# Attention scores as two alternating 64-row tiles in a fused Perceiver block: one PSUM bank per pair of heads

## The chip, the cores and the metric

One NeuronCore of a Trainium2 chip runs the whole program. The metric is the device time of one execution in microseconds (us), as the median of several runs. Engines are named as in the profile: PE is TensorE (its matrix products), PEld its weight loads, DVE VectorE, ACT ScalarE, POOL GpSimd, SP the queue of the transfers.

## The reference, cut to what matters

The program computes a cross attention, a gated linear-attention layer and a spline layer, one behind the other. The change touches only the cross attention:

```
B, N, C = x.shape                  # 16, 64, 512
M, H = cond.shape[1], 16           # 256 keys, 16 heads
Dh = C // H                        # 32
q = qdq(x) @ qdq(wq).T + bq
k, v = split(cond @ wkv.T + bkv)
attn = softmax(einsum('bnhd,bmhd->bhnm', q, k) * Dh**-0.5)
o = einsum('bhnm,bmhd->bnhd', attn, v)
out = qdq(o) @ qdq(wp).T + bp
```

## The kernel before

The attention runs in U = 64 steps u, one for each batch b = u // 4 and group g = u % 4 of four heads. Products that need more than one pass's precision are made of three matmuls of a high and a low part each (`split3`, L143 to L147: low times high, high times low, high times high, added up in PSUM).

The queries of a step lie in `qd_h` and `qd_l`, 128 rows (four heads of 32 dimensions) by 2 x 128 columns. Half i of them belongs to the pair of heads 2i and 2i + 1; only rows 64i to 64i + 63 of that half are filled (64 columns for each head, on its own 32 rows), and the other rows are zeros (set once, L453 and L454; filled by `queries_high` and `queries_low`). So `scores(u)` (L542) multiplies half i by all 128 rows of the keys `k_h`, `k_l` and gets 128 x 256 scores, two heads by 64 queries on the partitions, 256 keys along the row. It has six loads of 128 x 128 weights and six matmuls with 256 columns, and both halves share one PSUM bank; `ps_s` holds two such banks, for even and odd u.

What a step u does, in the order of each engine's program:

- PE (L571 to L638): waits for both exponentials of step u - 1 and for the copy of the transposes of u - 2; four transposes of the probabilities of u - 1 into `ps_pt` (L582); `scores(u)`; the keys (`project_k`, 12 matmuls) and the values (`project_v`, 6 matmuls) of the next batch; the product of step u - 1 with the values (L604, called PV below), once DVE has copied the transposes to `pT`. In some steps follow products for the queries (`turn_x`, `project_q`), for a weight (`turn_weight`) or for the output projection (`turn_outputs`, `project_outputs`).
- DVE (L895 to L972): the copy `pT` (`turned_weights`, L848), the maximum of the scores of step u (`maximum`, L856), the low part of the keys (`key_lo`, L762), and then work that belongs to the quantised output projection and to the queries, spread over eight steps (u % 8): the normalised attention output `o_n` (L942) where u % 4 is 1, `outputs_scale` where u % 8 is 2, `outputs_steps` in 3 and 4, `x_scale` in 4, `outputs_turned` in 6, `outputs_projected` and `residual` in 7.
- ACT (L722 to L756): the two exponentials of step u (L736), the high part of the keys (`key_hi`, L653), copies of the values and of the context; in the last four steps also the high part of a quarter of the next layer's weights (L754), whose low part POOL makes (L485).

For the last batch there are no next keys and values. There the order is another: from u = 61 on `scores(u + 1)` follows the transposes, so that the scores stand one step ahead (L584 to L590; u = 60 makes those of 60 and of 61), and DVE takes the maximum before the copy of the transposes (L897 to L902):

```
if U - G < u < U - 1:
    scores(u + 1)
if u < U:
    if u <= U - G:
        scores(u)
    if u == U - G:
        scores(u + 1)
```

Of the kernel before, what the change touches and what calls it, by code (L numbers as in the profile page):

```python
# [16 lines left out]
ALU = mybir.AluOpType  # L17
ACT = mybir.ActivationFunctionType
X = mybir.AxisListType.X

P = 128
B, N, D = 16, 64, 512
M = 256
# [18 lines left out]
def block_program(nc, a, out):  # L42
# [214 lines left out]
    sums = sb(pa, "sums", [P, 2, 2, 8])  # L257
    rsum = sb(pa, "rsum", [P, 2, 8])
    pT = sb(pa, "pT", [P, 2, 2, 2 * P])
    ps_s = [ps(pa, f"ps_s{i}", [P, 2, M]) for i in range(2)]  # L260
    ps_pt = ps(pa, "ps_pt", [P, 2, 2, P])
    ps_k = ps(pa, "ps_k", [P, 512])
    ps_v = ps(pa, "ps_v", [P, D])
# [109 lines left out]
    with nc.Block() as block:  # L373
# [113 lines left out]
        @block.tensor  # L487
        def _(pe):
            m_bf = ps_m[:].bitcast(BF16)

            def turn_weight(n, dst):
                pe.wait_ge(s_code, n + 1)
                for c in range(KC):
                    ins = pe.transpose(dst[:, c * P:(c + 1) * P], w_code[:, n % 2, c * P:(c + 1) * P], identb[:])
                ins.then_inc(s_tp, 1)

            def spread(i, dst):

                pe.wait_ge(s_diag, KC * (i + 1))
                for c in range(KC):  # L500
                    ins = pe.matmul(dst[:, c * P:(c + 1) * P], ones[:], diag[:, c], start=True, stop=True)
                ins.then_inc(s_bc, 1)

            def turn_x(t):

                pe.wait_ge(s_xcode, 2 * t + 2)
                for c in range(KC):
                    pe.transpose(m_bf[:, c * P:(c + 1) * P], x_code[:, c * P:(c + 1) * P], identb[:])
                pe.matmul(ps_m[:, 2 * P:3 * P], ones[:], x_diag[:], start=True, stop=True).then_inc(s_xt, 1)

            def project_q(t):
                pe.wait_ge(s_xqT, 2 * t + 2)
                for g in range(G):
                    for c in range(KC):
                        ins = pe.matmul(ps_m[:, g * P:(g + 1) * P], wqT[:, c, g * P:(g + 1) * P],
                                        xqT[:, t % 2, c], start=(c == 0), stop=(c == KC - 1))
                ins.then_inc(s_qps, 1)

            def project_k(b, g):

                pe.wait_ge(s_csplit, b + 1)
                if G * b + g:
                    pe.wait_ge(s_klo, G * b + g)
                for c in range(KC):
                    w = slice(g * P, (g + 1) * P)
                    ins = split3(ps_k[:, 0:M], kw_h[:, c, w], kw_l[:, c, w], c_h[:, b % 2, c], c_l[:, b % 2, c],
                                 c == 0, c == KC - 1)
                ins.then_inc(s_kt, 1)

            def project_v(b, r, half):  # L530

                if half == 0 and 2 * b + r:
                    pe.wait_ge(s_vsb, 2 * b + r)
                w = slice(D, 2 * D)
                m = slice(r * P, (r + 1) * P)
                for c in range(2 * half, 2 * half + 2):
                    ins = split3(ps_v[:], c_h[:, b % 2, c, m], c_l[:, b % 2, c, m], kw_h[:, c, w], kw_l[:, c, w],
                                 c == 0, c == KC - 1)
                if half:
                    ins.then_inc(s_vps, 1)  # L540

            def scores(u):  # L542
                b, g = u // G, u % G
                pe.wait_ge(s_klo, u + 1)
                pe.wait_ge(s_qd, 4 * (b + 1))
                if u >= 2:
                    pe.wait_ge(s_exp, 2 * u - 2)
                for i in range(2):
                    ins = split3(ps_s[u % 2][:, i], qd_h[:, b % 2, g, i], qd_l[:, b % 2, g, i],
                                 k_h[:, b % 2, g], k_l[:, b % 2, g], True, True)  # L550
                ins.then_inc(s_s, 1)

            pe.wait_ge(s_ones, 2)
            pe.wait_ge(s_const, 32)
            def turn_q(n):
                turn_weight(n, ps_o[n // 2][:].bitcast(BF16)[:, n % 2 * D:(n % 2 + 1) * D])

            turn_x(0)
            for n in range(2):
                turn_q(n)  # L560
            pe.wait_ge(s_kwl, KC)
            for g in range(G):
                project_k(0, g)
                if g == G - 1:
                    pe.wait_ge(s_tpc, KC)
                    project_q(0)
                project_v(0, g // 2, g % 2)
                if 1 <= g < 3:
                    turn_q(g + 1)
            spread(0, ps_pt[:].rearrange("p c i n -> p (c i n)"))  # L570
            for u in range(END):  # L571
                b, g, t, step = u // G, u % G, u // 8, u % 8
                if 1 <= u <= U:

                    pe.wait_ge(s_exp, 2 * u)
                    if u >= 2:
                        pe.wait_ge(s_ptc, u - 1)
                    else:
                        pe.wait_ge(s_bcc, 1)
                    for c in range(2):  # L580
                        for i in range(2):
                            ins = pe.transpose(ps_pt[:, c, i], probs[:, (u - 1) % 3, i, c * P:(c + 1) * P], ident[:])  # L582
                    ins.then_inc(s_pt, 1)
                if U - G < u < U - 1:  # L584
                    scores(u + 1)
                if u < U:
                    if u <= U - G:
                        scores(u)
                    if u == U - G:
                        scores(u + 1)  # L590
                    if b + 1 < B:
                        project_k(b + 1, g)
                        project_v(b + 1, g // 2, g % 2)
                if 1 <= u <= U:

                    b1, g1 = (u - 1) // G, (u - 1) % G
                    pe.wait_ge(s_ptc, u)
                    pe.wait_ge(s_vsb, 2 * b1 + 2)
                    if g1 == 0 and b1 >= 2:
                        pe.wait_ge(s_on, b1 - 1)  # L600
                    for i in range(2):
                        w = slice(g1 * P + i * N, g1 * P + (i + 1) * N)
                        for c in range(2):
                            ins = pe.matmul(ps_o[b1 % 2][:, w], pT[:, (u - 1) % 2, c, i * P:(i + 1) * P],  # L604
                                            v_sb[:, b1 % 2, c, w], start=(c == 0), stop=(c == 1))
                    ins.then_inc(s_pv, 1)


                if u == SPREAD:
                    pe.wait_ge(s_tpc, KC + 1)  # L610
                    spread(1, ps_m)
                if t + 1 < T and step == 2:
                    if t == 0:
                        pe.wait_ge(s_qt, 1)
                    elif t == 1:
                        pe.wait_ge(s_tpc, 2 * KC)
                    else:
                        pe.wait_ge(s_wpt, t - 1)
                    turn_x(t + 1)
                if t + 1 < T and step == 3:  # L620
                    project_q(t + 1)
                if u in WP_TURN:
                    n = WP_TURN.index(u)
                    if n == 0:
                        pe.wait_ge(s_qt, 2)
                    elif n == 1:
                        pe.wait_ge(s_bcc, 2)
                    else:
                        pe.wait_ge(s_tpc, KC + n)
                    turn_weight(KC + n, m_bf)  # L630
                if 1 <= t <= T and step == 5:
                    if t + 1 < T:
                        pe.wait_ge(s_qt, t + 2)
                    else:
                        pe.wait_ge(s_wpt, t - 1)
                    turn_outputs(t - 1, ps_m)
                if 1 <= t <= T and step == 6:
                    project_outputs(t - 1, ps_m)  # L638

        @block.scalar  # L640
        def _(act):
# [80 lines left out]
            for u in range(U):  # L722
# [10 lines left out]
                if u >= 3:  # L733
                    act.wait_ge(s_pt, u - 2)
                for i in range(2):
                    nc.scalar.activation(probs[:, u % 3, i], ps_s[u % 2][:, i], ACT.Exp, bias=nmax[:, u % 2, i:i + 1],  # L736
                                         accum_out=sums[:, t % 2, b % 2, 2 * g + i:2 * g + i + 1]).then_inc(s_exp, 1)
                if b + 1 < B:
                    key_hi(b + 1, g)
# [19 lines left out]
        def _(v):  # L759
# [91 lines left out]
            def maximum(u):  # L851
                if u < U:
                    v.wait_ge(s_s, u + 1)
                    if u >= 2:
                        v.wait_ge(s_exp, 2 * u - 2)
                    v.tensor_reduce(nmax[:, u % 2], ps_s[u % 2][:], X, ALU.max, negate=True).then_inc(s_max, 1)  # L856

            v.memset(ones[:], 1.0).then_inc(s_ones, 1)
            v.wait_ge(s_x[0], 16)
# [900 lines left out]
```

## Time and profile before

| | us |
|---|---|
| median of 3 runs (lowest to highest) | 904.37 (903.15 to 906.12) |
| span of the profiled execution, first to last instruction | 900.9 |
| the part of it with the 64 steps | 74.5 to 452 |
| PE busy | 737.9 (82%) |
| PE weight loads busy | 628.7 (70%) |
| DVE busy | 637.4 (71%) |
| POOL busy | 412.3 (46%) |
| ACT busy | 306.4 (34%) |

The profile gives no time of the profiled execution but its span. A busy PE counts a matmul from its start to its modelled end; matmuls that follow each other overlap, so the distance of their starts tells what one costs.

### The profile page before, as it was taken

To read this page: it belongs to the slowest core of one execution; us is meant where nothing else is said; L and a number is where in the kernel's file an instruction comes from. 1 tells how busy PE (TensorE), PEld (TensorE's weight loads), DVE (VectorE), ACT (ScalarE), POOL (GpSimd) and SP (SyncE) were. 2 spreads that over 40 slices of the span, in tenths; PEclk is the share of its full clock that TensorE was granted. 3 is DMA by queue.
4 is the path that set the end of the run, shared out by engine and by line. 5 is a ranking of instruction groups with operands and counts; after the bars stand their busy time and mean duration, and the time that the engine had idled before them with its cause. 6 is when DMAs were issued, how large, how long until landed. Compare 5 with 4: busy or idle time off the path is not lost. (4 is left out here: it accounts for less than half of the span.)

```text
span 900.9 us, 11474 instructions
## 1 busy us (share of the span) xinstructions
PE 737.9 (82%) x4169; PEld 628.7 (70%) x4169; DVE 637.4 (71%) x1057; ACT 306.4 (34%) x710; POOL 412.3 (46%) x302
## 2 busy tenths in 40 slices
PE   0075888898989898999778898899999999999330
PEld 0064777797979897999656676688888788888220
DVE  7978777758685848675768998743443589664877
ACT  2124343444444443453513345322222233211111
POOL 4624364575757566632413334343344345344104
PEclk9998999999999899999869998999999999999655
DMA  8011000040000000000030001323322322300002
GB/s 310 0 69 49 1 24 25 24 162 26 25 25 24 24 25 24 1 2 1 1 140 1 1 1 63 106 71 105 105 73 103 105 70 104 107 1 0 1 0 94
DMA packets 10648, 47.15 MB, mean 52 GB/s; under 512 B 1824, under 2 KB 2144, under 8 KB 9952
## 3 DMA queue, kind: packets, MB, share of 16 engines
q1 hardware_dynamic: 10592, 46.42, 14.6%
q8 instruction: 34, 0.56, 0.3%
q14 instruction: 22, 0.18, 0.1%
HBM read 44.31 MB, written 2.10 MB: 52 GB/s over the span
## 5 line engine op out<-in xcount | busy, mean ns | idle before, releaser
L1051 POOL TENSOR_TENSOR parts<-raw,parts 128x1536 fp32r<-128x1536 f32 x32 | 114.7, 3585 | 145.8 <-ACT parts L1047 145.8
L736 ACT ACTIVATE probs<-ps_s,nmax 128x256 f32<-128x256 f32 x128 | 59.5, 469 | 179.2 <-DVE nmax L856 179.0
L145 PE MATMUL ps_qkv<-yT_h,parts 128*128 128x512 f32 x256 | 102.9, 402 | 3.7 <-PEq L1126 3.3
L146 PE MATMUL ps_qkv<-yT_l,parts 128*128 128x512 f32 x256 | 102.4, 400 | 0.0
L147 PE MATMUL ps_qkv<-yT_h,parts 128*128 128x512 f32 x256 | 102.3, 400 | 0.0
L604 PEld LDWEIGHTS ps_o<-v_sb,pT 128*128 128x128 f32 x512 | 69.4, 202 | 39.0 <-DVE pT L848 35.3
L604 PE MATMUL ps_o<-v_sb,pT 128*128 128x64 f32 x512 | 70.2, 283 | 28.0 <-DVE pT L848 28.0
L1452 DVE TENSOR_TENSOR hid<-ps_qkv,gate 128x512 f32<-128x512 f32 x32 | 22.1, 690 | 98.7 <-PE ps_qkv L147 96.2
L762 DVE SCALAR_TENSOR_TENSOR k_l<-ps_k,bk,k_h 128x256 fp32r<-128x256 f32 x64 | 31.0, 484 | 74.1 <-ACT k_h L653 74.0
L444 POOL TENSOR_TENSOR qd_l<-q_f,qd_h 32x256 fp32r<-32x256 f32 x56 | 42.6, 761 | 81.4 <-ACT qd_h L675 78.2
L145 PE MATMUL ps_k<-parts 128*128 128x256 f32 x256 | 75.1, 293 | 0.2
L146 PE MATMUL ps_k<-parts 128*128 128x256 f32 x256 | 74.7, 292 | 0.0
L147 PE MATMUL ps_k<-parts 128*128 128x256 f32 x256 | 74.7, 292 | 0.0
L1429 ACT ACTIVATE gate<-ps_qkv 128x512 f32<-128x512 f32 x32 | 19.0, 595 | 158.9 <-PE ps_qkv L147 158.8
L450 POOL TENSOR_TENSOR parts<-c_raw,parts 128x1024 fp32r<-128x1024 f32 x16 | 38.7, 2417 | 64.0 <-ACT parts L649 63.8
L848 DVE COPY pT<-ps_pt 128x512 f32<-128x512 f32 x64 | 44.1, 690 | 30.0 <-PE ps_pt L582 27.6
L145 PEld LDWEIGHTS ps_qkv<-yT_h,parts 128*128 128x128 f32 x256 | 48.9, 191 | 16.0 <-issue 3.6
L1456 DVE CAST hid_h<-hid 128x512 fp32r<-128x512 f32 x32 | 58.7, 1836 | 1.1
L147 PEld LDWEIGHTS ps_qkv<-yT_h,parts 128*128 128x128 f32 x256 | 48.8, 191 | 11.9
L146 PEld LDWEIGHTS ps_qkv<-yT_l,parts 128*128 128x128 f32 x256 | 48.9, 191 | 11.5
L145 PEld LDWEIGHTS ps_k<-parts 128*128 128x128 f32 x256 | 51.5, 201 | 0.6 <-issue 0.5
L146 PEld LDWEIGHTS ps_k<-parts 128*128 128x128 f32 x256 | 51.2, 200 | 0.0
(322 smaller groups left out, 2062.3 us busy)
## 6 DMA issues: line engine op xcount, KB each, us to landing
raw<-in_wffn SPq DMA_DIRECT2D x32, 768.0 KB, 4.3
c_raw<-in_ctxT SPq DMA_DIRECT2D x16, 512.0 KB, 3.3
raw<-in_wqkvT SPq DMA_DIRECT2D x1, 3072.0 KB, 11.5
raw<-in_wkvT SPq DMA_DIRECT2D x1, 2048.0 KB, 9.8
out<-raw SPq DMA_DIRECT2D x8, 256.0 KB, 2.2
x_sb<-in_x SPq DMA_DIRECT2D x1, 1536.0 KB, 14.6
raw<-in_wq SPq DMA_DIRECT2D x1, 1024.0 KB, 6.4
raw<-in_wp SPq DMA_DIRECT2D x1, 1024.0 KB, 4.7
```

Source lines behind the costliest of these rows:

```text
L145: nc.tensor.matmul(out_ap, ll, rh, start=start, stop=False)
L146: nc.tensor.matmul(out_ap, lh, rl, start=False, stop=False)
L147: return nc.tensor.matmul(out_ap, lh, rh, start=False, stop=stop)
L444: pool.tensor_tensor(qd_l[r, b % 2, :, j // 2, c], q_f[r, :, b % 2 * N:(b % 2 + 1) * N], f32(qd_h[r, b % 2, :, j // 2, c]), ALU.subtract). ...
L450: pool.tensor_tensor(c_l[:, b % 2], c_raw[:, b % 2], f32(c_h[:, b % 2]), ALU.subtract).then_inc(s_csplit, 1)
L604: ins = pe.matmul(ps_o[b1 % 2][:, w], pT[:, (u - 1) % 2, c, i * P:(i + 1) * P], v_sb[:, b1 % 2, c, w], start=(c == 0), stop=(c == 1))
L736: nc.scalar.activation(probs[:, u % 3, i], ps_s[u % 2][:, i], ACT.Exp, bias=nmax[:, u % 2, i:i + 1], accum_out=sums[:, t % 2, b % 2, 2 * g ...
L762: v.scalar_tensor_tensor(k_l[:, b % 2, g], ps_k[:, 0:M], bk[:, g:g + 1], f32(k_h[:, b % 2, g]), ALU.add, ALU.subtract).then_inc(s_klo, 1)
L848: v.tensor_copy(pT[:, (u - 1) % 2].rearrange("p c n -> p (c n)"), ps_pt[:].rearrange("p c i n -> p (c i n)")).then_inc(s_ptc, 1)
L1051: nc.gpsimd.tensor_tensor(f_l[:, n % NR], f_raw[:, n % NR], f32(f_h[:, n % NR]), ALU.subtract).then_inc(s_fl, 1)
L1452: v.tensor_tensor(hid[:], ps_u[n % 2][:], gate[:, n % 2], ALU.mult).then_inc(s_hid, 1)
L1456: v.tensor_copy(hid_h[:, n % 2], hid[:]).then_inc(s_hidh, 1)
```

## The change

`ps_s` becomes one tensor of two banks, one bank for each half i, with the first 256 of 512 columns used. Each half is multiplied on its own 64 rows alone: weights of 64 rows by 128 columns, keys of 64 rows. The three matmuls of a half stay in their order, but the halves alternate, so that each matmul uses the other half of the array's rows than the one before. There are six loads and six matmuls in a step as before. As a bank now holds one step, `scores(u)` waits for the exponentials of u - 1, and the last steps lose their order: `scores(u)` is made in step u throughout. The maximum reads 2 x 256 columns out of two banks in one instruction, and each exponential one bank.

```
-    ps_s = [ps(pa, f"ps_s{i}", [P, 2, M]) for i in range(2)]
+    ps_s = ps(pa, "ps_s", [P, 2, 512])
...
-                if u >= 2:
-                    pe.wait_ge(s_exp, 2 * u - 2)
-                for i in range(2):
-                    ins = split3(ps_s[u % 2][:, i], qd_h[:, b % 2, g, i], qd_l[:, b % 2, g, i],
-                                 k_h[:, b % 2, g], k_l[:, b % 2, g], True, True)
+                if u >= 1:
+                    pe.wait_ge(s_exp, 2 * u)
+                for n, (q, k) in enumerate(((qd_l, k_h), (qd_h, k_l), (qd_h, k_h))):
+                    for i in range(2):
+                        r = slice(64 * i, 64 * i + 64)
+                        ins = pe.matmul(ps_s[:, i, 0:M], q[r, b % 2, g, i], k[r, b % 2, g], start=(n == 0), stop=(n == 2))
                 ins.then_inc(s_s, 1)
...
-                if U - G < u < U - 1:
-                    scores(u + 1)
                 if u < U:
-                    if u <= U - G:
-                        scores(u)
-                    if u == U - G:
-                        scores(u + 1)
+                    scores(u)
...
-                    nc.scalar.activation(probs[:, u % 3, i], ps_s[u % 2][:, i], ACT.Exp, bias=nmax[:, u % 2, i:i + 1],
+                    nc.scalar.activation(probs[:, u % 3, i], ps_s[:, i, 0:M], ACT.Exp, bias=nmax[:, u % 2, i:i + 1],
...
-                    v.tensor_reduce(nmax[:, u % 2], ps_s[u % 2][:], X, ALU.max, negate=True).then_inc(s_max, 1)
+                    v.tensor_reduce(nmax[:, u % 2], ps_s[:, :, 0:M], X, ALU.max, negate=True).then_inc(s_max, 1)
```

## Rows read from the trace of the kernel before

**Rows 1.** Windows (start:end, length, busy time by engine, PE clock): stretches without PE idle

```profile
core 0: us, PE busy (x) PEld busy (x) DVE busy (x) ACT busy (x) POOL busy (x), PEclk, DMA share, GB/s
174.58:197.05 22.47, 22.47 (x158) 21.01 (x158) 12.75 (x25) 10.83 (x32) 15.08 (x17) 0.93 0.16 59
220.53:242.08 21.55, 21.55 (x160) 20.08 (x161) 13.13 (x26) 11.32 (x33) 15.04 (x17) 1.00 0.08 28
312.72:336.36 23.64, 23.64 (x162) 22.17 (x161) 12.74 (x26) 10.94 (x32) 15.13 (x17) 0.90 0.08 24
382.43:418.63 36.20, 36.20 (x284) 33.94 (x283) 23.85 (x48) 16.80 (x52) 9.82 (x10) 1.00 0.01 2
```

**Rows 2.** Windows of the stretches between them, in which PE has idle time

```profile
197.05:220.53 23.48, 20.42 (x161) 18.39 (x159) 19.25 (x35) 9.18 (x29) 15.32 (x14) 1.00 0.29 122
336.36:360.58 24.22, 21.49 (x162) 19.64 (x161) 19.66 (x37) 9.92 (x31) 15.32 (x14) 0.96 0.07 23
```

**Rows 3.** DVE's timeline (start us, us, ...) in the stretch from 197.05 on

```profile
197.05 0.69 DVE L856 TENSOR_REDUCE nmax<-ps_s 128x2 f32<-128x512 f32 x1
...
203.11 0.69 DVE L848 COPY pT<-ps_pt 128x512 f32<-128x512 f32 x1
```

**Rows 4.** Timeline of ACT and PE at the end of step 52

```profile
395.85 0.47 ACT L736 ACTIVATE probs<-ps_s,nmax 128x256 f32<-128x256 f32 x1
...
396.91 0.28 PE L582 MATMUL ps_pt<-ident,probs 128*128 128x128 f32 x1
```

**Rows 5.** Timeline of PE and its weight loads, the scores of step 17, full clock

```profile
190.87 0.60 PE L582 MATMUL ps_pt<-ident,probs 128*128 128x128 f32 x4
191.21 0.19 PEld L145 LDWEIGHTS ps_s<-k_h,qd_l 128*128 128x128 f32 x1
191.23 0.36 PE L145 MATMUL ps_s<-k_h,qd_l 128*128 128x256 f32 x1
191.32 0.19 PEld L146 LDWEIGHTS ps_s<-k_l,qd_h 128*128 128x128 f32 x1
191.44 0.28 PE L146 MATMUL ps_s<-k_l,qd_h 128*128 128x256 f32 x1
...
191.91 0.28 PE L147 MATMUL ps_s<-k_h,qd_h 128*128 128x256 f32 x1
...
192.03 0.28 PE L145 MATMUL ps_k<-parts 128*128 128x256 f32 x1
```

**Rows 6.** Windows: the only 64-row weight loads at close distance (L1656, 16 of them)

```profile
874.50:878.20 3.70, 3.57 (x16) 3.48 (x16) 0.04 (x2) 0.00 (x0) 0.00 (x0) 0.50 0.00 0
```

**Rows 7.** Timeline of the weight loads of 128 rows in a stretch at half clock

```profile
438.41 0.33 PEld L146 LDWEIGHTS ps_s<-k_l,qd_h 128*128 128x128 f32 x1
438.62 0.33 PEld L147 LDWEIGHTS ps_s<-k_h,qd_h 128*128 128x128 f32 x1
```

**Rows 8.** Timeline of the last steps: PE, DVE and ACT

```profile
436.88 0.46 ACT L736 ACTIVATE probs<-ps_s,nmax 128x256 f32<-128x256 f32 x1
437.10 0.68 DVE L856 TENSOR_REDUCE nmax<-ps_s 128x2 f32<-128x512 f32 x1
...
437.49 1.11 PE L582 MATMUL ps_pt<-ident,probs 128*128 128x128 f32 x4 [0.54 <-ACT probs L736]
438.26 0.56 PE L145 MATMUL ps_s<-k_h,qd_l 128*128 128x256 f32 x1
...
439.47 0.42 PE L147 MATMUL ps_s<-k_h,qd_h 128*128 128x256 f32 x1
...
439.69 1.80 PE L604 MATMUL ps_o<-v_sb,pT 128*128 128x64 f32 x8
440.46 0.69 DVE L856 TENSOR_REDUCE nmax<-ps_s 128x2 f32<-128x512 f32 x1
...
444.02 0.69 DVE L856 TENSOR_REDUCE nmax<-ps_s 128x2 f32<-128x512 f32 x1 [0.19 <-PE ps_s L147]
...
445.21 0.47 ACT L736 ACTIVATE probs<-ps_s,nmax 128x256 f32<-128x256 f32 x1
...
447.67 2.10 DVE L368 TENSOR_TENSOR x_sb<-wp_t,xb 128x512 f32<-128x512 f32 x1
...
449.69 0.68 DVE L848 COPY pT<-ps_pt 128x512 f32<-128x512 f32 x1
```

## The prediction

> **What bounds the kernel now.** The chain of waits on the page covers only the last 60 us, which the change does not touch. So I read the 64 steps by windows, and cut them where PE stops being idle and where it starts again. The reader is to see two kinds of stretch that take turns. In the first kind PE is busy for the whole length [rows 1]: 22.47 of 22.47 us from step 14 to 18, and so again from 22 to 26, 30 to 34, 38 to 42 and 46 to 50 (three of these five are shown), and 36.20 of 36.20 us from the maximum of step 50 to that of step 57, with DVE at 24 to 36 us. In the second kind PE has idle time and DVE sets the pace [rows 2]: 20.42 of 23.48 us on PE, 19.25 on DVE, which stands in between for ACT's exponentials and key parts. The link between the two is the maximum of the scores: that of step 18 starts at 197.05, as soon as its scores are there, and from it DVE's own work runs on to the copy of the transposes at 203.11, 6 us later [rows 3], whatever PE does meanwhile. PE gets the lead back only at 220.53, when the exponential of step 21 lets the transposes go.
>
> So a shorter `scores` pays in the stretches of the first kind alone. They hold 5 x 5 = 25 sets of scores, and 7 more from step 51 to 57; there DVE is close behind PE (the second exponential of step 52 starts at 395.85 and ends half a us ahead of the transposes that need it, at 396.91 [rows 4]), so I count 6. That makes **31 sets** of 64. In steps 0 to 13 and in the stretches between, what PE saves becomes idle time.
>
> **What a set costs now.** From the first score matmul to the first key matmul are 0.80 us (191.23 to 192.03) [rows 5]; the starts of the last five stand 0.12 apart, and the first load stands ahead of the last transpose's end. The load of each next matmul starts when the one before it starts (191.32 ahead of 191.44: a load needs about 0.11 us until its matmul may go). So load and matmul take equally long here, and either alone would hold the rate of 0.12.
>
> **The change, part by part.**
>
> *Pairs of matmuls.* Six matmuls become three pairs on different rows. If both of a pair run side by side, loads too, a set loses three times 0.12, **0.35 us**. If only the matmuls do and the loads still follow each other, it loses nothing, as six loads of 0.11 are 0.66. A load of 64 rows is no shorter than one of 128: the sixteen at the end of the program take 3.48 us at half clock, 0.22 each [rows 6], as those of 128 rows do at that clock (438.41 to 438.62, 0.21) [rows 7]. No row shows loads on two halves of the rows at once, so the ends are 0 and 0.35. I take 0.35, since two matmuls side by side already need two streams of data at a time, one for each half of the rows, and I see no reason for the loads to differ.
>
> *Two changes of tiling per set*, from 128 rows (transposes) to 64 and back (keys). No row shows one without idle time around it. From below it costs nothing. The next price up is a load that can't go ahead: 0.11 each, 0.22 per set. From above PE is emptied as well: a matmul lasts 0.28 and the next may start after 0.12, so 0.16 are left to wait for, and 2 x (0.11 + 0.16) = 0.54 per set. I take 0.22, since the load is the part that every change must at least show, if the tiling holds for loads too. So x, the gain per set, is 0.35 - 0.22 = **0.13 us**, with the ends 0.35 and, with serial loads and emptying, -0.54.
> The Trainium skill, TensorEngine Tiling (Array Packing), section Key Properties, says that changing the tiling mode drains TensorE. By that rule the emptying is paid, and x would be -0.19. The same section says that different tiles run weight loads and matmuls in parallel; no row here shows either.
>
> *The wait of `scores(u)`* for the exponentials of u - 1 adds nothing up to step 60: the transposes ahead of it on PE wait for the same count.
>
> *The last steps* lose their lead. Now the maximum of step 61 starts at 437.10, beside the transposes of step 60, and those of 62 and 63 at 440.46 and 444.02 [rows 8]. After the change each has a chain of its own: exponential, transposes (0.77 from 437.49 to the scores at 438.26), scores (1.63 at half clock, perhaps 1.2 in pairs), maximum 0.7, exponentials 0.95; 3.6 us for each of three links from the exponential's end at 437.34. That puts the end of the last exponential at 448.2 where it was 445.68: +2.5. PV and the output's products also stand on PE between the links (1.8 us from 439.69 on), and behind each later maximum on DVE wait the copy to `pT` and then `o_n`, whose late PV holds PE again; ACT's part of the next weights and POOL's follow the exponentials. With all of it in line I get +5.5. Against it, DVE holds the last copy until 449.69 now, behind a residual of 2.10 us that runs beside POOL, and part of the delay falls into that. I take **+3**, with the ends +2 and +5.
>
> *The rest.* The maximum reads as many elements, 0.68 us, now from two banks; exponentials read the same 256 columns. Both at nothing: maxima and exponentials have over a microsecond to spare in the stretches that PE bounds. No transfer moves, nothing on SP's queue, and no POOL instruction changes place. At the head of the first, third and fourth stretch the clock is low (0.93 and 0.90 over whole stretches [rows 1]), where one set counts about double: -0.4.
>
> **The sum**: -31 x 0.13 = -4.0, -0.4, +3: **-1.4 us**. It is made on the span of 900.9; the median is 904.4, and the 3.5 us between are carried over unchanged: 903.0. The case's own range is x from 0.05 to 0.20 with the tail from +5 to +2: 899.8 to 907.9.
>
> **The rivals.**
>
> *Faster: the changes of tiling are free.* x = 0.35: -10.9 - 0.8, and a tail of +2.5: -9.2, **895.2**. For it speaks that loads are issued ahead here across transposes and products of another type without a gap of more than 0.09 (the first two score matmuls stand 0.21 apart) [rows 5]. Against it, that in all those both sides use the full array.
>
> *Slower: loads stay one after another.* It is decided on PE's path of weights: once six loads of 0.11 take longer than three pairs of matmuls, the pairs gain nothing, and the 0.22 for the two changes of tiling is pure loss in 32 sets: +7.0, with a tail of +4: +11, **915.4**; with the emptying, 0.54 a set, up to +22, 926. For it speaks that a load is as long as a matmul here, and as long on 64 rows. It is also the case in which the change does not do what it says.
>
> *Slower: pairs run side by side, but PE empties at each change.* x = -0.19: +5.9 and +3.5: +9.4, **913.8**; the Trainium skill's rule on drains, above, is this case.
>
> A longer idle PE at the end of DVE's stretches could also lengthen the spells at low clock at the head of the next: 21.55 us at clock 1.00 against 23.64 at 0.90 [rows 1], so up to 2 us in a stretch. It is in the bounds, not a case.
>
> **How the numbers follow.** Forecast 36%, free changes 28%, serial loads 26%, emptying 10%. A difference within 0.3%, 2.7 us, can't be told from none. Of the forecast some 8 in 36 fall below that, 24 within and 4 above. So faster 0.28 + 0.08 = 0.36, same 0.24, slower 0.26 + 0.10 + 0.04 = 0.40. Cases of both signs hold most of the chance, so the range is wide: from 894, which leaves out the better part of free changes (8%), to 917, which leaves out serial loads with more than half of the emptying (11%).
>
> **What would show it.** In the timeline of step 17 the starts of a pair's two matmuls: nearly together if pairs run side by side, 0.11 to 0.12 apart if loads are serial. From the last transpose's start to the first key matmul: 0.22 more than three pairs' time if the forecast's changes of tiling hold, 0.54 if PE empties. In the windows: stretches that PE fills shorter by 0.6 to 0.7 us each, those in between unchanged. In the last steps: the maximum of step 63 four to five us later than 444.02, relative to the exponential of step 60. The prediction is wrong in its size if the pair's spacing or the change's price differs from these, and in its kind if DVE's stretches grow or shrink too.

## The result and the profile after

The changed kernel takes 919.25 us (median of 4 runs, 909.62 to 923.31) where the kernel before takes 903.76 on the same chip: 1.0142 times, 95% interval 1.0077 to 1.0208. The ratio is an estimate from the fast runs, which leaves out the run of 923.31 as a slow one (over 1.5% above the fastest), while the median takes all four. A second set of runs (e4, below) gives 1.0169, 1.0129 to 1.0208. So it is slower by some 13 to 16 us, and its executions differ by 14 us among themselves, those of the kernel before by 5 to 9 within a job. The profiled execution has a span of 921.4 us, 20.5 more than before.

First the set of scores itself, in the timeline of the changed kernel, step 17 again (start us, length us, engine, line; "x2" are two instructions of one kind):

```profile
193.82 0.60 PE L583 MATMUL ps_pt<-ident,probs 128*128 128x128 f32 x4
194.36 0.19 PEld L551 LDWEIGHTS ps_s<-k_h,qd_l 64*128 64x128 f32 x2 [0.17 <-issue]
194.36 0.39 PE L551 MATMUL ps_s<-k_h,qd_l 64*128 64x256 f32 x2
194.47 0.19 PEld L551 LDWEIGHTS ps_s<-k_l,qd_h 64*128 64x128 f32 x2
194.58 0.28 PE L551 MATMUL ps_s<-k_l,qd_h 64*128 64x256 f32 x2
...
194.70 0.28 PE L551 MATMUL ps_s<-k_h,qd_h 64*128 64x256 f32 x2
194.90 0.19 PEld L145 LDWEIGHTS ps_k<-parts 128*128 128x128 f32 x1
194.91 0.39 PE L145 MATMUL ps_k<-parts 128*128 128x256 f32 x1
195.01 0.19 PEld L146 LDWEIGHTS ps_k<-parts 128*128 128x128 f32 x1
195.13 0.28 PE L146 MATMUL ps_k<-parts 128*128 128x256 f32 x1
```

Two matmuls with the length of one, and two loads with the length of one: the pairs run side by side, their loads 0.11 to 0.12 apart from pair to pair. But the first load now comes only 0.06 ahead of the transposes' modelled end (0.54 from their start to it, against 0.34 in [rows 5]), the first key matmul comes 0.21 behind the last pair instead of 0.12, and the second key matmul 0.22 behind the first. From the transposes to the second key matmul are 1.31 us; before they were 1.16 to the first and 0.12 more to the second, 1.28 [rows 5]. Three times 0.12, or 0.35, are gained, and the two changes of tiling take 0.38: the set is 0.03 us longer than before.

Then the windows, cut as in [rows 1] and [rows 2]:

```profile
199.93:223.54 23.61, 20.98 (x160) 18.01 (x161) 19.38 (x36) 9.28 (x29) 15.36 (x14) 0.98 0.30 122
223.54:247.72 24.18, 24.13 (x159) 20.80 (x160) 12.46 (x25) 11.33 (x33) 15.08 (x17) 0.88 0.08 24
391.08:427.53 36.45, 36.40 (x282) 32.08 (x284) 23.59 (x49) 16.92 (x52) 9.83 (x10) 1.00 0.01 2
```

The last one, all at full clock, answers to 36.20 [rows 1]: seven sets, 0.25 us more, 0.04 each. DVE's stretch is 23.61 against 23.48. But the stretch of steps 22 to 26 has gone from 21.55 at clock 1.00 to 24.18 at 0.88. That is where the time goes: by the maximum of step 60 the changed kernel is 9.0 us late (444.74 against 435.71), and 7.4 us of it were lost in five places, at the steps 10, 14, 22, 30 and 46, each at a granted clock of one half. At step 38 nothing is lost against this execution of the kernel before, which has a long spell of its own there.

To see it in all stretches alike, here are the windows from the maximum of step 14, 22, 30, 38 and 46 to that four steps later, in the kernel before:

```profile
176.54:197.05 20.51, 20.51 (x149) 19.05 (x149) 10.97 (x21) 9.12 (x27) 15.04 (x17) 0.98 0.18 64
223.09:242.08 18.99, 18.99 (x141) 17.52 (x140) 11.09 (x22) 9.01 (x27) 15.01 (x17) 1.00 0.09 28
268.29:288.76 20.47, 20.47 (x147) 19.01 (x147) 10.97 (x22) 9.12 (x27) 15.02 (x17) 0.97 0.08 26
315.10:336.36 21.26, 21.26 (x150) 19.79 (x150) 10.76 (x21) 9.12 (x27) 14.78 (x17) 0.94 0.09 27
362.39:382.43 20.04, 20.04 (x149) 18.57 (x149) 11.41 (x21) 9.01 (x27) 15.03 (x17) 1.00 0.00 1
```

and the changed one (two of five; the others have 21.61, 21.53 and 21.60 us at 0.92 or 0.93):

```profile
226.11:247.72 21.61, 21.56 (x147) 18.78 (x148) 10.42 (x21) 9.02 (x27) 15.04 (x17) 0.92 0.08 25
321.75:343.32 21.57, 21.52 (x147) 18.79 (x148) 10.41 (x21) 9.02 (x27) 14.98 (x17) 0.92 0.08 26
```

The same work takes 19.0 us when the clock stays up, 20.0 to 20.5 with a short spell at half clock near its head and 21.3 to 21.6 with a long one. The kernel before meets all of these, the changed one in this execution the longest each time.

Last the end of the attention, from the maximum of step 60 to the copy of the last transposes, before and after:

```profile
435.71:449.69 13.98, 11.28 (x68) 10.24 (x68) 9.55 (x16) 9.46 (x20) 10.27 (x3) 0.76 0.00 1
```

```profile
444.74:465.31 20.57, 16.01 (x73) 12.93 (x74) 8.04 (x16) 9.57 (x20) 10.32 (x3) 0.50 0.00 1
```

6.6 us more, all of it at half clock. VectorE's timeline of the changed kernel shows the new waits, which answer to the maxima of [rows 8]:

```profile
448.69 0.69 DVE L852 TENSOR_REDUCE nmax<-ps_s 128x2 f32<-128x512 f32 x1 [2.47 <-PE ps_s L551]
449.30 0.68 DVE L844 COPY pT<-ps_pt 128x512 f32<-128x512 f32 x1
...
454.26 0.69 DVE L852 TENSOR_REDUCE nmax<-ps_s 128x2 f32<-128x512 f32 x1 [3.27 <-PE ps_s L551]
...
461.11 0.69 DVE L852 TENSOR_REDUCE nmax<-ps_s 128x2 f32<-128x512 f32 x1 [5.23 <-PE ps_s L551]
```

9.0 and 6.6 make 15.6. The other 4.9 of this execution come behind the attention, at the first steps of the feed-forward part of the next layer. There a subtraction of VectorE (`hid_l`) and a product of POOL (`parts`) fall close together, before and after:

```profile
577.66 0.69 DVE L1458 TENSOR_TENSOR hid_l<-hid,hid_h 128x512 fp32r<-128x512 f32 x1
577.96 3.74 POOL L1051 TENSOR_TENSOR parts<-raw,parts 128x1536 fp32r<-128x1536 f32 x1 [0.62 <-ACT parts L1047]
```

```profile
592.93 3.42 POOL L1047 TENSOR_TENSOR parts<-raw,parts 128x1536 fp32r<-128x1536 f32 x1 [0.19 <-ACT parts L1043]
593.06 3.84 DVE L1454 TENSOR_TENSOR hid_l<-hid,hid_h 128x512 fp32r<-128x512 f32 x1
...
597.64 0.47 PE L145 MATMUL ps_t<-parts,hid_l 128*128 128x512 f32 x1 [4.49 <-DVE yT_l L1071]
```

Started 0.13 behind POOL's instruction instead of 0.30 ahead of it, VectorE's takes 3.84 us instead of 0.69; PE is idle for 4.49 instead of 0.91, and a short spell at half clock follows (granted clock 0.88 from 590.89 to 605.05, against 1.00 from 575.92 to 584.93 before). The profiled executions of e1 and f4 below have the same (3.93 and 3.84 us, and 5.1 and 4.6 us in all), the other thirteen, e4's among them, have 0.69: e4's delay stays at 10.1 us from the end of the attention to the end of the program. It comes with 128 rows too (e1), so the tiles are not needed for it; what decides the order, and how many of the runs without a profile have it, is not shown. Up to 5 us of a single run, and so of a median of few runs, can be this.

### The profile page after: what moved, and what is told of

Read it like the earlier page. It is cut to its first block and busy times, and to the rows that moved or that the text cites. A ratio compares the mean times of both kernels' runs of the same rounds, so it can differ in the third digit from the quotient of the medians.

```text
span 921.4 us, 11466 instructions
## 1 busy us (share of the span) xinstructions
PE 752.1 (82%) x4161; PEld 620.7 (67%) x4169; DVE 633.8 (69%) x1057; ACT 307.4 (33%) x710; POOL 412.2 (45%) x302
## 5 line engine op out<-in xcount | busy, mean ns | idle before, releaser
L145 PE MATMUL ps_qkv<-yT_h,parts 128*128 128x512 f32 x256 | 101.6, 397 | 3.7 <-PEq L1122 3.4
L147 PE MATMUL ps_qkv<-yT_h,parts 128*128 128x512 f32 x256 | 101.1, 395 | 0.0
L600 PEld LDWEIGHTS ps_o<-v_sb,pT 128*128 128x128 f32 x512 | 71.6, 207 | 40.7 <-DVE pT L844 36.9
L600 PE MATMUL ps_o<-v_sb,pT 128*128 128x64 f32 x512 | 72.9, 290 | 28.8 <-DVE pT L844 28.4
L145 PE MATMUL ps_k<-parts 128*128 128x256 f32 x256 | 84.5, 330 | 0.2
L146 PE MATMUL ps_k<-parts 128*128 128x256 f32 x256 | 77.2, 302 | 0.0
L147 PE MATMUL ps_k<-parts 128*128 128x256 f32 x256 | 76.9, 300 | 0.0
L145 PEld LDWEIGHTS ps_k<-parts 128*128 128x128 f32 x256 | 53.4, 209 | 9.4 <-issue 2.9
L1452 DVE CAST hid_h<-hid 128x512 fp32r<-128x512 f32 x32 | 56.8, 1774 | 1.1
L146 PEld LDWEIGHTS ps_k<-parts 128*128 128x128 f32 x256 | 54.1, 211 | 0.0
```

The source lines that it names most:

```text
L145: nc.tensor.matmul(out_ap, ll, rh, start=start, stop=False)
L146: nc.tensor.matmul(out_ap, lh, rl, start=False, stop=False)
L147: return nc.tensor.matmul(out_ap, lh, rh, start=False, stop=stop)
L1452: v.tensor_copy(hid_h[:, n % 2], hid[:]).then_inc(s_hidh, 1)
```

## The experiments

All times are medians; the ratios are estimates against the kernel before in the same job (its medians: 903.32 us beside e1 to e4, 902.47 beside f1, f2, h1 and h3, 902.59 beside f3, f4, k1 and g1, 901.51 beside m1 and m2). Each profile is of one execution.

**e1, undo the tiling alone.**

```
-                        r = slice(64 * i, 64 * i + 64)
+                        r = slice(0, P)
```

> The changed kernel with the scores multiplied on all 128 rows again (the zeros too), in the same alternating order, in two banks, and without a lead in the last steps. Theory A (in the changed kernel the pairs overlap but the two changes of tiling cost what they give; the 64-row sets lengthen the spells at half clock that stand at the head of the stretches which PE fills, 7 to 8 us by step 60; the lost lead costs 6 to 7 us in the last steps, and the next layer starts at half clock for it): from the first transpose to the second key matmul 1.28 us as before (1.31 in the changed kernel); the spells short again, so that the maximum of step 60 stands within 1.5 us of the 435.7 of before; the last copy of the transposes still 5 to 7 us late; 910 to 914 us. Theory B (the spells differ by how an execution happens to fall, not by the tiling): maximum of step 60 up to 9 us late here as well, 915 to 923 us. Theory C (the last steps are all of it): the same time as the changed kernel.

905.92 us (902.22 to 915.55, 12 runs), 1.0046 (1.0014 to 1.0078). In its profile, that of one of the longer runs (915.54), the maximum of step 60 is 0.2 us late and the last copy 7.7; the other 5.1 come with the stretched VectorE instruction above. So theory A holds up to step 60, but its 910 to 914 us was missed: eight of twelve runs lie below 907, and the lost lead costs less than 7 us in most. Most of the changed kernel's loss is the tiling.

**e2, the tiling with the lead given back.**

```
+    ps_kv = ps(pa, "ps_kv", [P, 2, 512])
+    ps_k, ps_v = ps_kv[:, 0], ps_kv[:, 1]
+    def banks(u):
+        return ps_kv if u > U - G and u % 2 else ps_s
...
+                if U - G < u < U - 1:
+                    scores(u + 1)
```

> The changed kernel with the lead of the last four steps given back: the scores of steps 61 and 63 go to the two banks of the keys and values, which are free by then, so that they stand one step ahead as before. Theory A: as late as the changed kernel up to the maximum of step 60 (+9 us), no more after it; 911 to 914 us. Theory B: the same last steps, but anything from 902 to 914 us by how the spells fall. Theory C: 903 to 905 us, as before.

(The last two lines are those of the kernel before, which the changed kernel lacks.) 910.69 us, 1.0086 (1.0059 to 1.0112). In the profile the maximum of step 60 is 6.7 us late and the last steps take 14.8 us against 14.0. That is as theory A said, a little better, and theory C is out.

**e3, the halves one after the other.**

```
-                for n, (q, k) in enumerate(((qd_l, k_h), (qd_h, k_l), (qd_h, k_h))):
-                    for i in range(2):
+                for i in range(2):
+                    for n, (q, k) in enumerate(((qd_l, k_h), (qd_h, k_l), (qd_h, k_h))):
```

> The changed kernel with its 64-row matmuls in the old order: three on the first half of the rows, then three on the second. Theory A: nothing overlaps but the one neighbouring pair at the switch of halves, so each set costs 0.2 to 0.35 us more than in the changed kernel, 31 sets or 6 to 11 us; 922 to 932 us. Rival: weights and matmuls of 64 rows are what is cheap, not the alternation, so the order makes no difference: the time of the changed kernel, 910 to 923 us.

912.71 us, 1.0089 (1.0060 to 1.0118): not slower than the changed kernel, so theory A's step on the order is wrong. Nor is the order shown to be a gain, although the median lies 7 us below e4's: in its profile the maximum of step 60 is 9.6 us late and the last steps take 19.3 us, much as in the changed kernel. The timeline of e3's PE says why the order does not matter:

```profile
194.75 0.39 PE L551 MATMUL ps_s<-k_h,qd_l 64*128 64x256 f32 x2
194.97 0.29 PE L551 MATMUL ps_s<-k_l,qd_h 64*128 64x256 f32 x2
195.09 0.29 PE L551 MATMUL ps_s<-k_h,qd_h 64*128 64x256 f32 x2
195.31 0.38 PE L145 MATMUL ps_k<-parts 128*128 128x256 f32 x1
```

The first matmul of the second half starts with the first of the first half, although two others stand between them in the program. The pairs form by themselves.
The Trainium skill, TensorE: Matmul & The Clock Gate, Part 3, says that matmuls start and end in program order, without reordering; these rows differ, and they decide here.

**e4, the changed kernel again.**

> The changed kernel once more, beside the others on the same chip. Theory A: the maximum of step 60 late by 6 to 10 us and spells at half clock of twice the length of before in most stretches, in this profile too; median 915 to 922 us. Theory B: a profile with other spells, the maximum of step 60 late by anything from 1 to 9 us; runs from 905 to 923 us.

919.72 us (912.83 to 923.14), 1.0169. Its profile is one of the shorter runs, with step 60 late by 4.9 us and no spell at step 14. So both have a part: where spells fall is a matter of the execution (theory B), but all ten runs of the changed kernel (909.62 to 923.31) lie above every run of the kernel before in any job (897.42 to 907.19).

**f1 and f2, where the tiled sets hurt.** Both are e2, with all 128 rows in the steps with u % 8 of 5, 6, 7 (f1), or tiles in those alone (f2).

```
+                        r = slice(0, P) if u % 8 in (5, 6, 7) else slice(64 * i, 64 * i + 64)
```

> The kernel with tiled scores and the lead given back (e2), but in the steps with u % 8 of 5, 6 and 7, which lie around the spells at half clock, the scores are multiplied on all 128 rows. Theory A1 (the 64-row sets within or just ahead of a spell keep the clock down for longer): spells as short as before, the maximum of step 60 within 2 us of the 435.7 of before; 903 to 906 us. Theory A2 (tiling costs by its sets in the other steps, or anywhere): the time of e2, 909 to 913 us.

> The other way round: e2 with 64-row tiles only in the steps with u % 8 of 5, 6 and 7, all 128 rows elsewhere. Theory A1: the long spells of e2 stay; 909 to 912 us. Theory A2: little is left of e2's loss, 904 to 907 us. If both f1 and f2 lie half-way, each tiled set counts by itself wherever it is.

f1: 903.03 us, 1.0015 (0.9998 to 1.0031). f2: 910.94, 1.0102 (1.0077 to 1.0126). Forty tiled sets in the other steps cost nothing that can be told, the twenty-four around the spells all of e2's loss: A1.

**f3 and f4, one step more closely.** The same, with u % 8 of 6 alone: the eight sets that run as a spell begins.

```
+                        r = slice(0, P) if u % 8 == 6 else slice(64 * i, 64 * i + 64)
```

> e2 (tiled, lead given back) with the scores on all 128 rows only in the steps with u % 8 of 6, which run just as a spell begins. Theory A1a (the set within the spell is what keeps the clock down): as f1, 902 to 905 us, and the maximum of step 60 mostly within 2 us of before. Theory A1b (the set of step 5, ahead of the spell, or that of step 7, behind it, decides): as e2, 909 to 913 us.

> e2 with 64-row tiles only in the steps with u % 8 of 6, eight sets of 64. Theory A1a: these eight sets bring all of the loss, 908 to 912 us. Theory A1b: little, 902 to 906 us.

f3: 903.02 us, 1.0006 (0.9987 to 1.0026). f4: 911.66, 1.0090 (1.0058 to 1.0121). Eight sets of 64 decide. The windows of f3, with 56 tiled sets:

```profile
222.53:243.03 20.50, 20.45 (x145) 17.82 (x146) 10.75 (x22) 9.01 (x27) 15.01 (x17) 0.96 0.08 26
269.36:288.35 18.99, 18.94 (x138) 16.31 (x139) 10.87 (x22) 8.91 (x27) 15.03 (x17) 1.00 0.08 28
314.50:333.50 19.00, 18.95 (x138) 16.32 (x139) 10.42 (x22) 8.90 (x27) 15.27 (x17) 1.00 0.07 25
```

and of f4, with eight:

```profile
225.93:247.45 21.52, 21.47 (x149) 19.94 (x149) 10.76 (x21) 9.13 (x27) 15.05 (x17) 0.93 0.07 25
273.68:295.20 21.52, 21.47 (x149) 19.93 (x149) 10.75 (x21) 9.13 (x27) 15.04 (x17) 0.93 0.07 25
321.27:342.85 21.58, 21.53 (x148) 20.00 (x149) 10.75 (x21) 9.13 (x27) 15.11 (x17) 0.92 0.08 26
```

f3 goes as fast as the kernel before in its best stretch, 19.0 us, in two of these three, and f4 stays at half clock as long as the changed kernel. The maximum of step 60 is 1.9 us ahead of that of the kernel before in f3's profile and 8.2 late in f4's. It is not so in every execution: three of f4's nine runs are below 908, one of f3's twelve is above 906. And in the profile of h1 (below), whose sets up to step 60 are all tiled as in the changed kernel, the five stretches take 19.0, 20.5, 19.0, 20.5 and 19.0 us, and the maximum of step 60 comes 1.2 us ahead of that of the kernel before. So tiled sets in these steps bring long spells in most executions, not in all; what decides in a single one stays open.

**m1 and m2, what of a tiled set does it.** m1 is the kernel before with one 64-row matmul of two columns ahead of the scores where u % 8 is 6; m2 is the kernel before with three of the six score matmuls left out there, so that those scores lack three of their four small terms.

```
+                if u % 8 == 6:
+                    r = slice(0, 64)
+                    pe.matmul(ps_s[u % 2][:, 0, 0:2], qd_l[r, b % 2, g, 0], k_h[r, b % 2, g, 0:2], start=True, stop=True)
```

> The kernel before with one matmul of 64 rows and two columns put ahead of the scores in the steps with u % 8 of 6 (its result is overwritten by the scores): the two changes of tiling alone, with all 128-row work kept. Theory S (the stop at each change of tiling, within a spell at half clock, is what holds the clock down): long spells as in f4, the five stretches from the maximum of step 14, 22, 30, 38 and 46 to that four steps later near 21.5 us each; 908 to 912 us. Theory W (the smaller amount of work that a tiled set shows is what does): stretches of 19 to 20.5 us as before, 902 to 905 us.

> The kernel before, with three of the six score matmuls left out in the steps with u % 8 of 6 (both products of a high with a low part but one), all on 128 rows: the shorter set alone, with no change of tiling. Theory W: long spells as in f4, stretches near 21.5 us less the 0.35 saved; 907 to 912 us. Theory S: stretches as before, 901 to 904 us. If neither m1 nor m2 loses, it takes both, or the half array itself.

m1: 905.40 us, 1.0038 (1.0020 to 1.0056), less than half of f4's loss. Of its stretches (19.4, 20.7, 20.9, 21.1 and 20.9 us) the first, at clock 1.00, is 0.4 longer than the 19.0 of the kernel before, the price of the two changes and the added matmul; the others lie between those of a short and of a long spell. m2: 901.17, 1.0001 (0.9979 to 1.0023), with stretches of 18.8 to 20.2. Neither the changes of tiling alone nor the smaller work alone gives f4's 8 us (1.0090). Whether it takes both, or the work on half of the array, stays open.

**k1, g1 and h1, the last steps.** k1 is the changed kernel with 128 rows from step 60 on; g1 copies the transposes ahead of the maximum there; h1 adds five bf16 matmuls (without use) behind each of the last four sets and ten after the last product.

```
-                        r = slice(64 * i, 64 * i + 64)
+                        r = slice(0, P) if u >= U - G else slice(64 * i, 64 * i + 64)
```

```
-                if u <= U - G or u >= U:
-                    turned_weights(u)
-                    maximum(u)
-                else:
-                    maximum(u)
-                    turned_weights(u)
+                turned_weights(u)
+                maximum(u)
```

```
+                    if u >= U - G:
+                        pe.wait_ge(s_vsb, 2 * B)
+                        keep_busy(ps_v[:], 5)
```

> The changed kernel with its last four sets of scores, of steps 60 to 63, on all 128 rows, still without a lead. Theory A (tiled sets in the idle last steps hold the clock down into the next layer): 912 to 916 us, that is e2 plus the 2 to 3 us that the lost lead costs without tiles (e1 against before). Rival (the lost lead costs the same 8 to 9 us with or without tiles there): 917 to 921 us, as the changed kernel.

> The changed kernel with VectorE's old order of the earlier steps in the last ones too: the copy of the transposes ahead of the maximum. Theory D (without a lead the maximum comes after the scores, 1.4 us later than the copy could go, and PE's product waits for that copy): each of three steps 0.7 to 1.4 us shorter, and a PE that is idle for less: 912 to 917 us. Rival (the chain from exponential to exponential sets the last steps, and the copy is off it): the time of the changed kernel.

> The changed kernel with PE kept at work in the last four steps: five matmuls of 128 x 512 bf16 into the free bank of the values after each of the last four sets of scores, and ten after the last product (their results are not used). Theory A (what the lost lead costs is largely half clock: idle PE in the last steps and in the first steps of the next layer): no spell of 31 to 34 us there, 6 to 10 us less than the changed kernel, 909 to 914 us. Rival (the lost lead costs by its chain of waits alone): the same time or 1 to 3 us more than the changed kernel, as the added matmuls stand in the way of the transposes.

k1: 911.28 us, 1.0109 (1.0081 to 1.0137). g1: 912.81, 1.0105 (1.0083 to 1.0127). h1: 911.17, 1.0108 (1.0074 to 1.0142). Each median is 7 to 8 us below e4's, but so is that of e3, whose last steps are those of the changed kernel; so the medians do not show what these edits gain, and h1's profile, of its fastest run (904.04), owes its short time mostly to the steps ahead of 60, which the edit does not touch. What they show is in the windows from the maximum of step 60 to the last copy, one execution each, of e4, g1 and h1:

```profile
440.57:459.87 19.30, 14.96 (x74) 11.82 (x74) 8.03 (x16) 9.38 (x20) 10.30 (x3) 0.58 0.00 1
```

```profile
442.73:458.54 15.81, 14.65 (x73) 11.86 (x74) 8.33 (x17) 8.96 (x20) 10.33 (x3) 0.59 0.01 1
```

```profile
434.51:451.09 16.58, 15.46 (x89) 10.62 (x89) 8.09 (x17) 9.38 (x20) 10.33 (x3) 0.79 0.00 1
```

15.8 and 16.6 us where the changed kernel has 20.6 and, in e4, 19.3. k1 has 17.5, but e1, without any tiles, 21.5 at clock 0.53. With the lead these steps take 14.0 to 15.5 us in every profile, at clocks from 0.56 (e2) to 1.00 (h3). So the lost lead brings 2 to 7 us. e4 and g1 have the same clock and the same work, and 3.5 us between them: that much of e4's 5.3 is not the clock but the chain, the copy that stands behind the maximum and PE's product that waits for it. The rest, and the further 1.3 us at the changed kernel's clock of 0.50, the runs do not part cleanly.

**h3, the kernel before with PE kept busy** wherever it waits for VectorE.

```
+                        if step in (4, 5) or u < 14:
+                            keep_busy(ps_s[(u + 1) % 2][:].rearrange("p i n -> p (i n)"), 5)
```

> The kernel before (128 rows, lead kept) with such matmuls wherever PE waits for VectorE: five in each of steps 0 to 13 and in the steps with u % 8 of 4 and 5, into the bank of scores that is free, five in each of the last four steps and ten after them. Theory A (half clock costs 1 to 2 us in each stretch that PE fills, and more at the change of layers): the spells at 175, 267, 311, 359, 437 and 451 us gone or shorter, 4 to 10 us less than before, 894 to 900 us. Rival (the spells are covered by VectorE's work, so their end brings nothing): within 2 us of before.

902.18 us, 1.0006 (0.9982 to 1.0030): no gain, so theory A misses here. In the profile the spells at the heads are gone but one, and the maximum of step 50 comes 4.9 us earlier; then the ten matmuls added in the steps 52 and 53, which lie in a stretch that PE fills, take 2.2 back, and step 60 comes 2.7 earlier. The median shows none of it. No version of the change was found that beats the kernel before; f3 equals it.

## Why the prediction was wrong

The forecast was 903.0 us, no change that can be told, out of -4.0, -0.4 and +3. Measured is a loss of some 13 to 16 us, above the range of 894 to 917. The 20.5 us of the profiled execution are the changes of tiling (+1), the clock (+7.4), the last steps (+6.6) and the VectorE instruction behind the attention (+4.9), but for 0.6.

*Which stretches count* was right: the stretches that PE fills take the change, those between them keep their length (23.61 us against 23.48).

*Side by side* was right: loads and matmuls of a pair overlap, and the 0.35 us is there. The rival of serial loads, whose 915.4 lies nearest to the result, is wrong in its mechanism.

*The changes of tiling* were mis-sized: 0.22 us was forecast, 0.38 measured, between the exposed load and the full emptying of 0.54. So x is -0.03 instead of +0.13, and -4.0 becomes +1. The two rivals with x of 0.35 and -0.19 miss as well.
The Trainium skill, TensorEngine Tiling (Array Packing), Key Properties, says that a change of the mode drains TensorE and that tiles run loads and matmuls in parallel. The trace agrees with the second, and with the first in that each change costs about 0.19 us; that is less than the 0.27 that I had made of it.

*The last steps* were mis-sized: +3, with +5 as the end; 5.3 to 6.6 us in the two profiles of the changed kernel. The links were put at 3.6 us each; the maxima of the steps 61 to 63 stand 5.57 and 6.85 apart. The copy behind the maximum was named, but its delay counted as covered in part by the residual of 2.10 us; PE's product waits for the copy in each of three steps, the residual takes 0.69 now, and the last copy waits for PE.

*The clock* is the step that failed. The prediction had "up to 2 us in a stretch" for longer spells at half clock, put it down to a longer idle PE ahead of the stretch, and called it "in the bounds, not a case". It is the largest part of the loss: 7.4 of the 9.0 us by step 60 in the profile, and in the runs the 1.0086 of e2, of which f3 shows nothing (1.0006). The cause was another too: not the idle time, but the tiled set that runs as the spell begins (f3 against f4); why such a set does it, the runs leave open. [rows 1] had the size in it, 21.55 against 23.64 us for the same work; the mistake was to ask only what the change does to idle time, and not what it does to PE's work while the clock is low.

*Behind the attention* the forecast had no term. The 4.9 us there are in the profiled execution and not in e4's; whether a run meets them is luck as far as is known, and they come without tiles too (e1).

## What to carry to other kernels

Two matmuls on half of the rows each do run side by side here, loads too and in either order, but a change of tiling and back costs as much as three pairs save: it needs longer runs of tiled work between the changes. Where PE's clock drops and comes back in a regular pattern, look at what the change alters in the matmuls that run while it is low; eight of 64 sets decided some 8 us. And a step done ahead takes the order of the other engines with it: VectorE's maximum ahead of the copy suited the lead, and without the lead it held PE's product up (3.5 us, e4 against g1). Before a difference of 5 us between single runs is put down to a change, look at the layers that it does not touch.

## What the runs showed of the hardware

The matmuls of two row halves pair up even when the program has them three and three (e3: both first ones start at 194.75). A tiled set within a spell at half clock keeps the clock down longer in most executions (f3 against f4): the stretch behind it takes 21.5 us instead of 19.0 to 20.5; the change of tiling alone (905.4 us) and the smaller work alone (901.2 us) do not do the same (911.7 us). Work added to an idle PE took all but one of the spells at the heads of stretches away in h3's profile and gained nothing in its median. A VectorE subtraction of 128 x 512 took 3.84 us beside a POOL product and 0.69 ahead of it (the changed kernel against the kernel before).
